# An inverse wavelet step after a group norm: a unit's transfers in four pieces by columns, and stores from SP's queue

### Which function is being tuned?

```python
# x: [4, 256, 256, 256] float32 (image, row, column, channel); h: 8 taps
def kernel_reference(x, h):
    return x + _L0_conv_ref(_gn(x), h)        # _gn: group norm, 32 groups, eps 1e-5

def _L0_conv_ref(x, h):                       # inverse wavelet step along rows, columns and channels
    h0 = h[::-1]
    h1 = where(arange(8) % 2 == 0, -1, 1) * h
    out = x
    for axis in range(1, x.ndim):
        s, w = split(out, 2, axis=axis)       # the halves are the low and the high part
        out = _recon_axis(s, w, h0, h1, axis) # upsample by 2 (wrapping round), filter, add
    return out
```

### What does the change do?

The transfers of `x` (apart from the first 8 units, which are loaded as before), of the residual and of the result, one per unit so far, are each split by columns into four. A row of such a transfer had 11,264 bytes for `x` and 8,192 for the other two; it has 2,816 and 2,048 now. Whoever waits for a tile waits for all four pieces. The stores of units 0 to 30 are issued from SP, in one sequence with its loads: after the load of `x` of unit v + 10 comes the store of unit v - 1, then the residual of unit v + 2.

```diff
+PIECES = 4
+X_PIECE, R_PIECE = PT // PIECES, CHUNK // PIECES
+DMA = 16
...
+        def x_count(v):
+
+            return sum(DMA if u < UNITS else DMA * PIECES for u in range(v % RING, v + 1, RING))
...
-                sp.dma_start(x_ring[v % RING][:, :], x[v // UNITS, v % UNITS]).then_inc(x_loaded[v % RING], 16)
+                for a in range(0, PT, X_PIECE):
+                    sp.dma_start(x_ring[v % RING][:, a:a + X_PIECE], x[v // UNITS, v % UNITS, :, a:a + X_PIECE]
+                                 ).then_inc(x_loaded[v % RING], DMA)
...
-                    sp.wait_ge(stored[s], 16 * (v // RS))
-                sp.dma_start(resid[s][:, :], resid_in[v // UNITS, v % UNITS]).then_inc(resid_loaded[s], 16)
+                    sp.wait_ge(stored[s], DMA * PIECES * (v // RS))
+                for a in range(0, CHUNK, R_PIECE):
+                    sp.dma_start(resid[s][:, a:a + R_PIECE], resid_in[v // UNITS, v % UNITS, :, a:a + R_PIECE]
+                                 ).then_inc(resid_loaded[s], DMA)
+
+            def store(v):
+                sp.wait_ge(added, RANGES * (v + 1))
+                for a in range(0, CHUNK, R_PIECE):
+                    sp.dma_start(out[v // UNITS, v % UNITS, :, a:a + R_PIECE], resid[v % RS][:, a:a + R_PIECE]
+                                 ).then_inc(stored[v % RS], DMA)
...
                 if v + RING < ALL:
                     load_x(v + RING)
+                if v >= 1:
+                    store(v - 1)
                 if v >= 2 and v - 2 + RS < ALL:
                     load_resid(v - 2 + RS)
...
             sp.wait_ge(last_stored, 4 * 16)
+            for s in range(RS):
+                sp.wait_ge(stored[s], DMA * PIECES * ((ALL - 1 - s + RS - 1) // RS))
...
-            for v in range(ALL - 1):
-
-                pool.wait_ge(added, RANGES * (v + 1))
-                pool.dma_start(out[v // UNITS, v % UNITS], resid[v % RS][:, :]).then_inc(stored[v % RS], 16)
-            for s in range(RS):
-                pool.wait_ge(stored[s], 16 * ((ALL - 1 - s + RS - 1) // RS))
...
-                    pe.wait_ge(x_loaded[v % RING], 16 * (v // RING + 1))
+                    pe.wait_ge(x_loaded[v % RING], x_count(v))
...
-                    dve.wait_ge(x_loaded[v % RING], 16 * (v // RING + 1))
+                    dve.wait_ge(x_loaded[v % RING], x_count(v))
...
-                    dve.wait_ge(resid_loaded[v % RS], 16 * (v // RS + 1))
+                    dve.wait_ge(resid_loaded[v % RS], DMA * PIECES * (v // RS + 1))
```

### What did one profiled run look like?

One profiled execution on the slowest core, in us unless ns is written; L12 is line 12 of the kernel. 1 busy time (PEld: TensorE's weight loads), 2 busy tenths in 40 slices (PEclk: granted clock), 3 DMA queues, 4 the chain that ended last, 5 costly groups with the idle time before them and its releaser, 6 DMA issues.

```text
span 441.4 us, 16525 instructions; the slowest of 8 cores (422.4 to 441.4 us)
## 1 busy us (share of the span) xinstructions
PE 348.6 (79%) x7000; PEld 338.7 (77%) x7000; DVE 242.8 (55%) x521; ACT 201.4 (46%) x386; POOL 20.4 (5%) x42
## 2 busy tenths in 40 slices
PE   0001897978995989787898969798878998999995
PEld 0001886978995979687897869798878988999995
DVE  2698618873665526884556514995647512333333
ACT  0010087342442587342444477434444596555461
POOL 0000300000000000000000000000000000000000
PEclk9999999896998999998999998999999999999999
DMA  7999999875787899986797899977976566556625
GB/s 200 332 334 323 340 332 328 320 236 179 246 333 284 302 346 299 345 287 230 286 356 278 283 326 302 348 280 293 370 259 226 161 189 236 193 202 240 233 98 194
DMA packets 17065, 120.82 MB, mean 274 GB/s; under 512 B 2400, under 2 KB 2912, under 8 KB 5344
## 3 DMA queue, kind: packets, MB, share of 16 engines
q1 hardware_dynamic: 12528, 87.25, 59.7%
q0 software_dynamic: 4464, 32.51, 18.2%
HBM read 86.20 MB, written 33.55 MB: 271 GB/s over the span
## 4 chain that ended last, share of the span: by engine, by line
PE 74%; issue 12%; SPq 5%; DMA 5%; ACT 2%; DVE 2%; DVEq 0%; ACTq 0%
PE ps_hw L374 47%; PE ps_c L360 26%; DMA x_ring<-x 5%; SPq L261 3%; SPq L263 2%; ACT z L436 2%; PE ps_stat L327 1%; PE ps_stat L342 0%; DVE records L483 0%; ACT stash L443 0%; DVE dev L549 0%; SPq L267 0%; DVE dev L551 0%; SPq L247 0%; DVE dev L553 0%
## 5 line engine op out<-in xcount | busy, mean ns | idle before, releaser
L374 PE MATMUL ps_hw<-m_hw,z 128*64 128x112 f32 x4096 | 237.6, 263 | 29.9 <-issue 29.2
L374 PEld LDWEIGHTS ps_hw<-m_hw,z 128*64 128x64 f32 x4096 | 214.0, 139 | 35.0 <-issue 34.3
L436 ACT ACTIVATE z<-ps_c 64x384 f32<-64x384 f32 (+1 forms) x320 | 162.1, 507 | 171.0 <-PE ps_c L360 168.2
L603 DVE TENSOR_TENSOR resid<-ps_hw,resid 128x496 f32<-128x496 f32 (+2 forms) x160 | 99.5, 622 | 161.2 <-PE ps_hw L374 160.6
L360 PE MATMUL ps_c<-mc_full,x_ring 115*64 115x96 f32 x2816 | 154.1, 251 | 16.0 <-issue 14.1
L360 PEld LDWEIGHTS ps_c<-mc_full,x_ring 115*64 115x64 f32 x2816 | 138.3, 140 | 18.9 <-issue 18.6
L483 DVE BATCH_NORM_STATS2 records<-x_ring 128x6 f32<-128x512 f32 (+1 forms) x192 | 114.5, 636 | 21.0 <-DMA x_ring<-x 20.6
L319 POOL DMA_DIRECT2D out<-resid x31 | 16.7, 539 | 365.7 <-DVE resid L607 365.7
L327 PE MATMUL ps_stat<-shares,ones 128*128 128x18 f32 (+1 forms) x16 | 3.4, 292 | 31.2 <-DVE shares L523 31.2
L327 PEld LDWEIGHTS ps_stat<-shares,ones 128*128 128x128 f32 x16 | 2.6, 203 | 32.0 <-issue 31.4
L382 PE MATMUL ps_hw<-ones 128*128 128x128 f32 x64 | 10.6, 342 | 11.2 <-DVE records L483 11.2
(11 more groups left out here) (27 smaller groups left out, 23.7 us busy)
## 6 DMA issues: line engine op xcount, KB each, us to landing
x_ring<-x SPq DMA_DIRECT2D x24, 1408.0 KB, 12.5
resid<-resid_in SPq DMA_DIRECT2D x32, 1024.0 KB, 8.1
out<-resid POOLq DMA_DIRECT2D x31, 1024.0 KB, 9.4
x_extra<-extra SPq DMA_DIRECT2D x4, 1504.0 KB, 15.4
x_ring<-x SPq DMA_DIRECT2D x8, 640.0 KB, 20.8
x_ring<-x SPq DMA_DIRECT2D x6, 768.0 KB, 19.6
x_ring<-x SPq DMA_DIRECT2D x2, 512.0 KB, 21.7
out<-resid SPq DMA_DIRECT2D x1, 608.0 KB, 3.4
```

The costliest lines, as they stand in the source:

```text
L374: mm = nc.tensor.matmul(ps_hw[g % BANKS_HW][at:at + HALF, i * OWN:i * OWN + N1], z[:, FIRST[j] + i, at:at + HALF], m_hw[:, (n + 1) % 2, :] ...
L436: ins = nc.scalar.activation(to[:, :, q, :], src[q * 64:q * 64 + 64, 0:n * CO].rearrange("p (n c) -> p n c", c=CO), ACT.Copy)
L603: ins = nc.vector.tensor_tensor(r, src[:, 0:size], r, ALU.add)
```

### What were the times without the change?

| | |
|---|---|
| time, median of 3 runs | 447.22 us (442.79 to 448.05) |
| the profiled execution's own time | 442.92 us |
| its span, slowest core (core 0) | 441.4 us |
| spans of the other cores | 422.4 to 438.3 us |
| mean granted TensorE clock, core 0 | 0.976 |
| TensorE busy | 348.6 us, 79% |
| VectorE busy | 242.8 us, 55% |
| ScalarE busy | 201.4 us, 46% |
| DMA | 120.82 MB, mean 274 GB/s |

### What was predicted before the run?

Past the first 55 us TensorE was taken as the bound, 349 us busy. From 447 us, 24 us of shorter issue waits came off and 4 us went back on; the prediction said 426 us, range 411 to 445.

### Faster or slower?

The kernel now needs 3.9% more time.

The change made the kernel slower: 463.23 us (median of 4, 458.3 to 464.99) against 445.05 us before (median of 4), a ratio of 1.039 (95% interval 1.027 to 1.050). The profiled execution took 464.99 us, its slowest core (core 0) 463.4 us.

A forecast was written before the change was run, and what follows sets the result against it.

The forecast's parts named there:

- The step that named this: SP's queue: twelve issues per unit instead of two, at 0.33 us each about 4 us of a unit's 12, no limit.
- The term that carried the sum: TensorE's issue waits, 55 to 350 us: 41.6 us would fall to 15 or 20, gaining 22 to 27 us.
- the reasoning: TensorE's issue waits, 41.6 us, read as waiting for instruction blocks behind rows of 8 to 11 KB from two queues.
- The give-back: After 55 us, DMA limits, packet costs and VectorE's longer waits for x at batch boundaries take back 3 to 5 us.
- The case for the other side: DMA engines: 37,000 more packets at 30 ns add 70 us per engine to 344; about 460 us; slower given 0.13.

### Why was the prediction wrong?

The prediction was 426 us, 21 us faster, in a range of 411 to 445 us (its sum, 447 - 24 + 4, gives 427); the change takes 463.2 us, 3.9% more than before. The direction was wrong.

**The main cause: SP's sequence of twelve issues, with `x` last.** After the change SP issues, at the end of each stage, four pieces of the store, four of the residual and only then four of the next `x`. In the mean of the eight cores the last piece of `x` is issued 8.7 us after the stage's last add and landed 18.6 us after it, where the whole `x` was issued after 1.9 us and landed after 13.8; a stage lasts some 12 us and the statistics want the tile about one stage later. So VectorE waits for `x` 70.8 us instead of 14.1, and what it owes TensorE comes late: TensorE stands 11.9 us for VectorE instead of 0.8, and these 11.1 us are the largest part of the 19.5 us by which the mean span grew. Most of them, 8.3 us, are spent at the image ends, where TensorE needs the next image's statistics; 2.8 us are waits for adds. With the same pieces, queue and bytes but `x` issued ahead of the store and the residual, its last piece is issued 2.8 us after the stage's last add and landed after 11.8, the waits for `x` are 12.3 us, no wait for statistics is left, and the kernel is 1.8% instead of 3.9% slower than before: 9.2 of the 19.5 us of mean span come back.

The split is the half that makes `x` late. With the stores moved to SP but not split, `x` is issued after 2.7 us and landed after 15.6, and VectorE waits 24.9 us for it. With the split alone, the stores left with Pool, it is issued after 5.7 us but landed after 18.2, as late as with the change: VectorE waits 59.7 us for it, TensorE 11.0 us for VectorE, and the kernel is 2.8% slower than before. There too other work stands ahead of `x` in SP's sequence, namely the residual's four pieces and a wait until an earlier store has landed.

**The step that named this and failed** was the sentence that twelve transfers per unit at 0.33 us are about 4 us of a unit's 12 and "no limit". It had two faults. It weighed SP's issues as a rate, while `x` stands last, so the whole series is added to the time until it arrives. And 0.33 us was read from an issue with no other transfer of the queue under way; with four pieces of everything the medians on the slowest core were 0.59 us for `x`, 0.56 us for the residual and 0.45 us for the store, 6.4 us for twelve.

**The term that carried the sum failed too**: that TensorE's issue waits, 41.6 us on the slowest core from 55 to 350 us, would fall to 15 or 20 us with shorter rows. They were 38.3 us there, and over the eight cores 34.8 us before and 36.8 us after. Splitting alone, with the stores left on Pool's queue, gave 34.9 us. Half of the reasoning held: the waits hang in good part on the DMA engines' load. With three quarters of each store left out, they fell to 22.4 us and the kernel was 4.0% faster. But what shortened them was fewer bytes; shorter rows of the same bytes, kept in the engines longer (380.9 us of engine time with the split alone, 345.7 us before), did not. Nor did one data queue instead of two: with whole transfers and `x` first, one queue gave 43.1 us. Whether TensorE waits for instructions in those gaps, as the prediction read it, no run shows directly.

**The give-back was seen and mis-sized.** The prediction said that a store queued ahead of the next `x` might lengthen VectorE's waits for it at the batch boundaries, and took 3 to 5 us for this and the load on the DMA engines. The waits grew in every stage with statistics, by 56.7 us in all, and the prediction did not follow them to TensorE. The place was right for most of what TensorE paid, 8.3 us at three image ends; the size was not.

**The clock was left out.** TensorE's busy time rose by 6.4 us with the same matmuls. Three neighbouring stretches of core 7 after the change (PE busy first, granted clock third from the end):

```profile
335.00:340.00 5.00, 0.59 (x15) 0.40 (x9) 4.57 (x13) 0.97 (x2) 0.00 (x0) 1.00 0.78 211
340.00:345.00 5.00, 4.08 (x40) 4.04 (x42) 2.46 (x8) 0.55 (x1) 0.00 (x0) 0.55 0.42 143
345.00:350.00 5.00, 5.00 (x84) 5.00 (x82) 1.93 (x6) 2.48 (x6) 0.00 (x0) 0.76 0.82 281
```

TensorE stood still for 5.3 us, to 340.9 us, for the statistics; in the next stretch it was granted 0.55 of full speed in the mean, near the lower of its two levels (1.2 GHz), and did 40 matmuls in 4.1 us of work. Such a stall is paid twice. But this is the smaller part of the 6.4 us: with `x` first, where TensorE never waited for the next image's statistics, its busy time was still 350.7 us, 4.5 us more than before.

**The case for the other side** was that each smaller packet costs about 30 ns, so that DMA becomes the bound at about 460 us. The time came out near that, but in good part by luck: engine time rose by 48 us over the eight cores, which would be 20 ns for each of the 37,600 additional packets (an estimate, 48.1 us times 16 engines over the packets). But moving the stores without splitting already raised it by 14.5 us with rows as long as before, and with `x` first the same small rows took 385.0 us of engine time and the loss was halved. The Trainium skill, "DMA: Bandwidth & Descriptors", section "Measured (HBM→SBUF, 128 partitions, SWDGE, issued from GpSimd)", advises transfers of 1 MiB or more for 75% of the peak rate. The runs here point the same way: four pieces of 256 to 352 KB in place of one took 35 us more engine time with the stores on Pool.

**What stays open.** With `x` first 1.8% remain, and 3.5% with whole transfers in that order. In the latter hardly anything waits for `x`: what is left is 8.3 us of issue waits and 4.2 us of TensorE's busy time. The longer issue waits go with the stores on SP (39.1 us with whole transfers in the old order, 43.1 with `x` first, 34.8 before); why they do was not tried. The busy time rose by as much with the split alone and the stores on Pool, to 350.6 us, so it does not come from the queue alone; the granted clock fell in all these runs, and no run shows what else lowers it. With the split alone, the residual's pieces, SP's wait for a store to land (it went on past the stage's last add in 38 of 160 cases) and a longer way from the last issue to landing (12.5 us, against 9.9 with the change) all delay `x`; no run separates them.

### What carries over to other kernels?

Count the issues that one engine puts in front of the transfer that is wanted first: in a sequence they are a delay, not a rate, and with earlier transfers under way each here took 0.45 to 0.59 us in the median instead of 0.33. Whoever merges loads and stores in one sequence should put the transfer with the shortest time to its reader first, and cut transfers only if someone uses a piece before the others have arrived; here nobody does, and the cut alone cost 2.8%. A hypothesis on waits that the profile calls "issue" should be tested by its own lever (bytes here) before a gain is booked on it.

### What did the runs show of the hardware?

- Transfers of 32 partitions with rows of 8 to 11 KB kept the DMA engines 1.00 busy at 268 GB/s (150 to 250 us), while transfers of 128 partitions reached 331 GB/s at 0.94 in the kernel before (150 to 200 us); the kernel with them, its stores on SP, was 11.8% slower than before.
- The same transfers with the same rows took more of the engines' time when the stores went through SP's hardware queue, together with the loads, than through Pool's: 360.2 us for both against 345.7 us.
- Leaving out 24 MB of 121 MB of transfers, all of them stores that no compute engine reads, made the kernel 4.0% faster; TensorE's issue waits fell by 12.4 us and its busy time by 4.2 us (means of the eight cores).
- An SP issue of 128 rows took 0.33 us with no other transfer of its queue under way; with nine to twelve under way its median was about 0.6 us (eight cores of the kernel after the change).
